# Expert outputs added into four sum rows a token for the last 24 experts, 1 KB weight packets, and identity products in two TensorE waits

## What was changed

- The experts 40 to 63 (`LATER = 40`) no longer write a row of their own for each token and rank. Their scatter adds (`compute_op=ALU.add`) into a new DRAM tensor, `expert_sums`, with four sum rows a token; expert `t` adds to sum row `t % 4`. The rows are cleared ahead of time by two more 2 MB fills. Their row number is one addition instead of four operations, and their weighting moves from VectorE to ScalarE.
- `expert_out` then holds the first 40 experts alone. Its eight tiles are loaded on ScalarE's queue from step 46 on, one each second step, and VectorE adds them up within steps 50 to 65, half a tile a step. After the last experts only the four sum rows (4 MB) are loaded, one MB each, and three additions of 128x2048 and eight of 128x256 stand ahead of the stores.
- An SBUF partition of the gate and up weights holds two neighbouring rows of the matrix, which are 1 KB in one piece (before: rows 128 apart, 512 B each), and the transposes take every second column of the record to match. The late weights are loaded from step 16 on instead of 24.
- `keep_busy` issues products of the identity with itself, 22 after the last logits and 70 ahead of the experts.

```diff
 LATE = 2 * NST
-SUMS = ((0, 1), (1, 3), (3, 5), (5, 7), (7, 8))
+LATER = 40
+NSUM = 4
...
         xg_dram = nc.dram_tensor("dispatched", [NREC + T * TOPK, REC], F32, kind="Internal").ap()
-        yk_dram = nc.dram_tensor("expert_out", [T * TOPK + NREC, DM], F32, kind="Internal").ap()
+        yk_dram = nc.dram_tensor("expert_out", [T * TOPK + NSUM * P * LATER, DM], F32, kind="Internal").ap()
+        ys_dram = nc.dram_tensor("expert_sums", [T * TOPK + NSUM * P + NSUM, DM], F32, kind="Internal").ap()
...
         row = v2(ra(8, U32), 8)
-        yall = v2(big[:, 0:NT * TOPK * DM], NT)
+        yall = v2(big[:, S_END:S_END + NT * TOPK * DM], NT)
+        ysums = v2(big[:, S_END + NT * TOPK * DM:S_END + (TOPK + NSUM) * NT * DM], NSUM)
...
         msc1, msc2, row_done = sem("msc1"), sem("msc2"), sem("row_done")
-        yk_ld = [sem(f"yk_ld{r}") for r in range(5)]
+        yk_ld = [sem(f"yk_ld{r}") for r in range(4)]
+        ysb_later = sem("ysb_later")
         out_done, stored = sem("out_done"), sem("stored")
...
                 sp.dma_start(ykz[:, 2 * j:2 * j + 2], zeros[:, :].unsqueeze(1).to_broadcast([P, 2, 4 * DM])
+                             ).then_inc(zero_done, 16)
+            def fill_sums(j):
+                rows = ys_dram[0:T * TOPK, :].rearrange("(p i r) d -> p i (r d)", p=P, r=TOPK)
+                sp.dma_start(rows[:, 4 * j:4 * j + 4, 0:NSUM * DM], zeros[:, :].unsqueeze(1).to_broadcast([P, 4, NSUM * DM])
                              ).then_inc(zero_done, 16)
...
                     fill_rows(c - 8)
+                if c >= 14:
+                    fill_sums(c - 14)
...
                 dst = big[:, bass.ds(place * SLOTW, 2 * SLOTW)]
-                gu = dst[:, 0:4 * DM].rearrange("p (w g f) -> p w g f", g=2, f=FE)
+                gu = dst[:, 0:4 * DM].rearrange("p (a g w) -> p a g w", g=2, w=ND * FE)
                 for g, w in enumerate((w_gate, w_up)):
-                    sp.dma_start(gu[:, :, g, :], w[bass.ds(e, 2)].rearrange("a (c p) f -> p (a c) f", p=P)
+                    sp.dma_start(gu[:, :, g, :], w[bass.ds(e, 2)].rearrange("a (p c) f -> p a (c f)", c=ND)
                                  ).then_inc(signal, 16)
...
-            FROM = 24
+            FROM = 16
...
-            sp.wait_ge(yd_ps, NE)
-            for r in range(4):
-                sp.wait_ge(scattered[r], 16 * (NE // 4))
-            for i, (lo, hi) in enumerate(SUMS):
-                src = yk_dram[lo * P * TOPK:hi * P * TOPK, :].rearrange("(t p k) d -> p t (k d)", p=P, k=TOPK)
-                sp.dma_start(yall[:, lo:hi, :], src).then_inc(yk_ld[i], 16)
+            for a in range(NSUM):
+                sp.wait_ge(yk_ld[a], 32)
+                sp.wait_ge(scattered[a], 16 * (NE // 4))
+                src = ys_dram[0:T * TOPK, :].rearrange("(t p r) d -> p t r d", p=P, r=TOPK)[:, :, a]
+                sp.dma_start(v2(ysums[:, a], NT), src).then_inc(yk_ld[a], 16)
             for t in range(NT):
...
             pool.iota(tok8[:, :], [[P * TOPK, NT]], base=-1, channel_multiplier=TOPK, **io).then_inc(consts, 1)
-            pool.iota(empty_row[:, :], [[CAP, NE]], base=T * TOPK + 1, channel_multiplier=1, **io).then_inc(consts, 1)
+            pool.iota(empty_row[:, :], [[NSUM * P, NE]], base=0, channel_multiplier=0, **io).then_inc(consts, 1)
             pool.memset(initrec[:, 0:DM], 0.0).then_inc(consts, 1)
...
             pool.memset(initrec[:, DM + TOPK:REC - 1], 0.0).then_inc(consts, 1)
-            pool.memset(initrec[:, REC - 1:REC], -1.0).then_inc(consts, 1)
+            pool.iota(initrec[:, REC - 1:REC], [[1, 1]], base=T * TOPK, channel_multiplier=NSUM, **io).then_inc(consts, 1)
             pool.memset(zeros[:, :], 0.0).then_inc(consts, 1)
...
                     states(k)
-            pool.wait_ge(zero_done, 16 * 8)
+            pool.wait_ge(zero_done, 16 * 10)
...
                     pool.wait_ge(scattered[r % 4], 16 * (2 * q + r // 4))
-                pool.wait_ge(ysb_done, t + 1)
+                later = low >= LATER
+                if later:
+                    pool.wait_ge(ysb_later, t - LATER + 1)
+                else:
+                    pool.wait_ge(ysb_done, t + 1)
                 pool.sem_inc(go, 1)
+                if later:
+                    pool.indirect_dma_start(ys_dram, bass.IndirectOffsetOnAxis(row[:, r], 0), ysb[:, r, :], None,
+                                            compute_op=ALU.add).then_inc(scattered[r % 4], 16)
+                    return
                 pool.indirect_dma_start(yk_dram, bass.IndirectOffsetOnAxis(row[:, r], 0), ysb[:, r, :],
...
-            run_steps(pool, NE, 8, [(0, scatter)])
+            run_steps(pool, NE, 8, [(0, scatter)], cuts=(LATER,))
...
+            def weigh(t, r, q, low):
+                if low >= LATER:
+                    act.wait_ge(yd_ps, t + 1)
+                    act.wait_ge(row_done, t + 1)
+                    act.activation(ysb[:, r], bank(6 + r % 2)[:, 0:DM], ACT.Copy, scale=wsl[:, r]).then_inc(ysb_later, 1)
+            def load_outputs(t, r, q, low):
+                i = (low - LATER - 6) // 2
+                if low % 2 == 0 and 0 <= i < NT:
+                    if i == 0:
+                        for n in range(4):
+                            act.wait_ge(scattered[n], 16 * (LATER // 4))
+                    if i >= 4:
+                        act.wait_ge(yk_ld[i % 4], 16)
+                    src = yk_dram[i * P * TOPK:(i + 1) * P * TOPK, :].rearrange("(p k) d -> p (k d)", k=TOPK)
+                    act.dma_start(yall[:, i], src).then_inc(yk_ld[i % 4], 16)
             act.preload_act_table(ACT.Silu)
-            run_steps(act, NE, 8, [(0, xgT_evac), (1, silu), (2, hT_evac)])
+            run_steps(act, NE, 8, [(0, xgT_evac), (0, load_outputs), (1, silu), (2, hT_evac), (3, weigh)],
+                      cuts=(LATER, LATER + 16))
...
+            def keep_busy(count):
+                for _ in range(count):
+                    mm(M7[:, 0:P], ident[:, :], ident[:, :], True, True)
             for k in range(LAST):
...
                         logits(NB - 1, h)
+                        if h == 1:
+                            keep_busy(22)
                 if 0 <= t - 4 < NU - 3:
...
                 for c in range(ND):
-                    ins = pe.transpose(bank(r % 2)[:, c * P:(c + 1) * P], xg[:, r, c * P:(c + 1) * P], ident[:, :])
+                    ins = pe.transpose(bank(r % 2)[:, c * P:(c + 1) * P], xg[:, r, c:DM:ND], ident[:, :])
                 ins.then_inc(xgT_ps, 1)
...
                     pe.wait_ge(h_done, t - 1)
+                gu = columns(t, r, low, r % 2 * 2 * DM, 2 * DM).rearrange("p (g c f) -> p g c f", g=2, c=ND)
                 for c in range(ND):
-                    ins = mm(bank(2 + r % 2)[:, 0:2 * FE], xgT[:, r % 2, c],
-                             columns(t, r, low, r % 2 * 2 * DM + c * 2 * FE, 2 * FE), c == 0, c == 1)
+                    ins = mm(v2(bank(2 + r % 2)[:, 0:2 * FE], 2), xgT[:, r % 2, c], gu[:, :, c], c == 0, c == 1)
                 ins.then_inc(gu_ps, 1)
...
                 pe.wait_ge(hT_sb, t + 1)
-                if low >= 2:
+                if low >= LATER + 2:
+                    pe.wait_ge(ysb_later, t - LATER - 1)
+                elif low >= 2:
                     pe.wait_ge(ysb_done, t - 1)
...
             pe.wait_ge(pos_used, NT)
+            keep_busy(70)
             pe.wait_ge(ld_pre, 24 * (NSLOT + NMORE))
-            run_steps(pe, NE, 8, [(0, xg_turn), (1, gate_up), (2, h_turn), (3, down)], cuts=(NSLOT + NMORE,))
+            run_steps(pe, NE, 8, [(0, xg_turn), (1, gate_up), (2, h_turn), (3, down)], cuts=(LATER, NSLOT + NMORE))
...
                     dve.wait_ge(scattered[r % 4], 16 * (2 * q + r // 4 - 1))
+                if low >= LATER + 8:
+                    dve.wait_ge(ysb_later, t - LATER - 7)
+                elif low >= 8:
                     dve.wait_ge(ysb_done, t - 7)
-                if low >= 2:
+                if low >= LATER + 2:
+                    dve.wait_ge(msc1, t + LATER - 1)
+                elif low >= 2:
                     dve.wait_ge(msc1, 2 * t - 2)
...
                                          op1=ALU.mult, accum_out=wsl[:, r]).then_inc(msc1, 1)
+                if low >= LATER:
+                    dve.tensor_scalar(row[:, r], xg[:, r, REC - 1:REC], float(r % NSUM + 1), None, ALU.add
+                                      ).then_inc(row_done, 1)
+                    return
                 dve.scalar_tensor_tensor(out=junk[:, ru, 8:16], in0=top_i, scalar=me, in1=rank1[:, :],
...
             def weigh(t, r, q, low):
+                if low >= LATER:
+                    return
                 dve.wait_ge(yd_ps, t + 1)
...
-            run_steps(dve, NE, 8, [(1, gated), (2, rows), (3, weigh)])
-            for t in range(NT):
-                y = yall[:, t]
-                dve.wait_ge(yk_ld[(t + 1) // 2], 16)
-                link(dve.tensor_tensor(y[:, 0:4 * DM], y[:, 0:4 * DM], y[:, 4 * DM:8 * DM], ALU.add))
```

(23 more changed lines are left out.)

## What the kernel has to compute

```python
logits = x2 @ gate_w.T
probs = jax.nn.softmax(logits.astype(jnp.float32), axis=-1)
top_w, top_i = jax.lax.top_k(probs, K)                 # K = 8
...
pos = jnp.sum(jnp.cumsum(onehot, axis=0) * onehot, axis=-1) - 1
valid = pos < C                                        # C = 128 slots an expert
...
xg = jnp.zeros((E * C + 1, d), dtype=x.dtype).at[safe_loc].set(x2[tok])[:E * C]
xg = xg.reshape(E, C, d)                               # E = 64, d = 256
h = jax.nn.silu(jnp.einsum('ecd,edf->ecf', xg, w_gate)) * jnp.einsum('ecd,edf->ecf', xg, w_up)
y = jnp.einsum('ecf,efd->ecd', h, w_down).reshape(E * C, d)
y_tok = y[loc] * flat_w[:, None]
out = jnp.zeros((T, d), dtype=x.dtype).at[tok].add(y_tok)
```

## The kernel as it stood

| | before |
|---|---|
| median of 3 runs | 625.25 us (623.26 to 625.87) |
| the profiled execution | 627.51 us, span 625.8 us |
| TensorE busy | 521.4 us (83%) |
| VectorE busy | 449.9 us (72%) |
| ScalarE busy | 369.4 us (59%) |
| GpSimd busy | 284.7 us (45%) |
| DMA | 96.74 MB, 155 GB/s over the span |
| mean granted TensorE clock | 0.917 |

### Its profile

One profiled execution on the slowest core, in us unless ns is written; L12 is line 12 of the kernel. 1 busy time (PEld: TensorE's weight loads), 2 busy tenths in 40 slices (PEclk: granted clock), 3 DMA queues, 4 the chain that ended last, 5 costly groups with the idle time before them and its releaser, 6 DMA issues. The chain is left out here.

```text
span 625.8 us, 10828 instructions
## 1 busy us (share of the span) xinstructions
PE 521.4 (83%) x2656; PEld 401.3 (64%) x2664; DVE 449.9 (72%) x1397; ACT 369.4 (59%) x998; POOL 284.7 (45%) x289
## 2 busy tenths in 40 slices
PE   7887777778999999999989999999813999999500
PEld 5432443445677887778878789998602888888400
DVE  4559986877979788787676585477530888888658
ACT  2898967647969678695655856656411554545200
POOL 1416544534666466664047127107632455556500
PEclk9877798998999999999999999999955999999855
DMA  7225667555533122200982029302294458986295
GB/s 254 78 75 122 193 173 193 153 172 172 174 102 102 32 77 96 101 2 15 304 241 82 11 69 361 118 1 101 100 318 144 131 158 283 295 270 204 104 398 205
DMA packets 88602, 96.74 MB, mean 155 GB/s; under 512 B 7234, under 2 KB 80602, under 8 KB 87530
## 3 DMA queue, kind: packets, MB, share of 16 engines
q1 hardware_dynamic: 77498, 75.66, 40.2%
q0 software_dynamic: 6144, 17.34, 7.5%
q10 hardware_dynamic: 4912, 3.17, 1.9%
HBM read 60.20 MB, written 35.78 MB: 153 GB/s over the span
## 5 line engine op out<-in xcount | busy, mean ns | idle before, releaser
L985 PE MATMUL ps<-big 128*128 128x256 f32 (+6 forms) x1856 | 434.9, 375 | 29.7 <-DVE ps L1496 9.4
L985 PEld LDWEIGHTS ps<-big 128*128 128x128 f32 (+2 forms) x1864 | 300.8, 182 | 114.0 <-DVE ps L1496 24.1
L615 POOL TENSOR_TENSOR big<-big 128x512 f32<-128x512 f32 x64 | 86.9, 1359 | 123.6 <-DVE big L1505 102.5
L650 POOL DMA_INDIRECT dispatched<-big x64 | 62.7, 980 | 75.1 <-DVE big L1714 41.0
L679 POOL DMA_INDIRECT expert_out<-big x64 | 61.4, 960 | 56.9 <-issue 39.6
L862 ACT ACTIVATE big<-big 128x256 f32<-128x256 f32 x128 | 57.9, 502 | 42.4 <-DVE big L1627 42.4
L1616 DVE CUSTOM_DVE_ANT_0 big<-ps,big 128x256 f32<-128x256 f32 x128 | 49.0, 419 | 33.4 <-PE ps L985 31.0
L851 ACT ACTIVATE big<-big 128x256 f32<-128x256 f32 x128 | 63.4, 499 | 1.0 <-DVE big L1616 0.4
L769 ACT ACTIVATE big<-big 128x255 f32<-128x255 f32 x128 | 56.9, 498 | 1.3 <-issue 0.9
L965 ACT ACTIVATE big<-ps 128x256 f32<-128x256 f32 x64 | 24.6, 384 | 42.1 <-PE ps L1361 41.9
L985 PE MATMUL ps<-big,ident 128*128 128x512 f32 x68 | 44.5, 743 | 1.2 <-POOL big L615 0.9
(11 more groups left out here) (208 smaller groups left out, 650.6 us busy)
## 6 DMA issues: line engine op xcount, KB each, us to landing
dispatched<-initrec SPq DMA_DIRECT2D x8, 1092.0 KB, 9.5
big<-dispatched SPq DMA_DIRECT2D x32, 273.0 KB
big<-state_rows SPq DMA_DIRECT2D x16, 512.0 KB, 5.3
expert_out<-zeros SPq DMA_DIRECT2D x8, 1024.0 KB, 8.0
big<-in_L_ffn_w_gate SPq DMA_DIRECT2D x32, 256.0 KB
big<-in_L_ffn_w_up SPq DMA_DIRECT2D x32, 256.0 KB
big<-in_L_ffn_w_down SPq DMA_DIRECT2D x32, 256.0 KB
big<-expert_out SPq DMA_DIRECT2D x3, 2048.0 KB, 14.0
```

The lines of the kernel that those rows point to most:

```text
L615: pool.tensor_tensor(place, hst[s % 2], c_row(s), ALU.mult).then_inc(prod_done, 1)
L650: pool.indirect_dma_start(xg_dram, bass.IndirectOffsetOnAxis(loc[:, (2 * b + h) % 4, i:i + 1], 0), rec[:, (2 * b + h) % 4, :], None).then_ ...
L985: mm = lambda o, a, b, s, e, **k: pe.matmul(o, a, b, start=s, stop=e, **k)
```

## Expected

The prediction took TensorE to bound the kernel while the experts run, with an unoverlapped tail behind them. Its terms, -21 + 9 + 1 - 2.5, gave -13.5 us and so 612 us, 603 to 622 in 8 of 10 cases.

## Measured

The kernel now needs 0.59% more time.

| | before | after |
|---|---|---|
| median of 5 runs | 624.14 us (623.26 to 625.87) | 628.17 us (625.15 to 629.86) |
| ratio of the times | | 1.0059, 95% interval 1.0034 to 1.0083 |
| span of the profiled execution | 625.8 us | 623.2 us |
| DMA over the span | 96.74 MB, 155 GB/s | 105.18 MB, 169 GB/s |
| mean granted TensorE clock | 0.917 | 0.948 |

The change makes the kernel slower by 0.6%. The profiled execution of after is the fastest of its five (625.15 us), that of before (627.51 us) is slower than each of its five, so the two traces show a span 2.6 us shorter where the medians are 4 us apart the other way. The traces tell where the time went within one execution; the medians decide what a change is worth.

What follows compares the result with a forecast made beforehand.

Steps and rivals of the forecast that it cites:

- a tail shorter by 21 us: After the last landing: about 11 us instead of 32, with 5 us for the last MB and three earlier sum rows alongside.
- 9 us given back on VectorE: Steps 50 to 65: old sums make VectorE the bound, about 2.2 us a step against 1.65, costing 9 us.
- 1 us for slower landings: Scatters of the last 24 experts: an adding scatter lands more slowly, 1 us added in all.
- 2.5 us gained by the identity products: TensorE's wait from 460.9 to 479.4 us: products at full clock halve the first four products' 2.07 us, saving about 2.5.
- the DMA queues beside the experts: Last expert steps: loading 8 MB competes with records and scatters, said to point the same way as VectorE's loss; no size.
- The named way to slower: Last 24 experts: late adding scatters outlast four in flight, 2.6 us each instead of 1.65, 632 us; chance of slower 0.08.

## Looking back

### Why the prediction was wrong

**What happened.** The time rose from 624.14 to 628.17 us; the prediction was 612 us, from a tail shorter by 21 us, 9 us given back on VectorE, 1 us for slower landings and 2.5 us gained by the identity products. The main cause of the miss is that the change fills the DMA queues twice, beside the last experts and again in the tail. With the 8 MB load cut to one eighth the changed kernel took 616.37 us; with plain scatters in place of adding ones as well it took 613.5 us. That this last time lies near the forecast is luck: VectorE cost less than forecast, and the tail more.

**The step that failed most: the DMA queues beside the experts.** The prediction gave the 8 MB that move into the last steps one sentence, that their competition "points the same way", and no price. Their price is the largest of all: 12 us by the ratios, with the load cut to an eighth. After the change the DMA share from 545 to 590 us is 1.05, the load of an expert pair's records, which lands in 4.3 us when the big load is cut, takes 8 to 10 us, and three such loads stand in the chain that the end waited for. TensorE waits 8.3 us for records in all. With plain scatters in place of adding ones it still waits 9.7 us for them. The trace before had a part of the warning. From 545 to 590 us its DMA share was 0.67, which leaves 238 us of engine time on 16 engines. An estimate: the weights that are now loaded earlier give back about 134 us (2.36 of the 5.77 MB on a queue that took 45.4%), the 8 MB took 334 us (46.4%), and adding scatters cost 70 us a MB more than plain ones, over 200 us for 24 of them. So over 530 us of work meet about 370 us of free time. The Trainium skill, DMA: Bandwidth & Descriptors, section "Queues, rings and completion order", says that each DMA engine takes turns between the queues that have work, a packet at a time. The trace agrees in direction: the records' load, on its own queue, slows by about two when the 8 MB stand on ScalarE's queue.

**Right in sum, wrong in cause: VectorE.** The prediction put 9 us on VectorE, at 2.2 us a step. The stretch from the first to the last expert did grow by 8.2 us, but VectorE was not the cause, so that agreement is luck: with its additions cut to eight columns the kernel took 626.9 us, no different. Only when the load was cut did VectorE set the pace, at 1.89 us a step against about 1.64, which over 16 steps is at most 4 us and not 9. The estimate of the gaps was too high.

**Mis-sized: the adding scatters.** The prediction added 1 us for all of them. They cost about 7 us by the ratios and 5 us by the plain medians: with plain writes in their place the changed kernel took 623.36 us. There are two parts. GpSimd spends 1.55 us on each and 0.3 us between two, against 0.96 us for a plain one, so that its shortest interval of 1.86 us is longer than TensorE's step of 1.64 us. In the trace after, 8.2 us pass from the last product to the start of the last scatter, against 2.5 us before. And they hold the DMA engines: from 545 to 590 us, with the large load cut, the scatters' queue takes 50.7% of 16 engines for 3.26 MB, where the plain scatters of before took 21.5% for 3.70 MB. That is 112 us of engine time a MB against 42. How the 5 to 7 us divide between the two parts was not measured. The Trainium skill, DMA: Bandwidth & Descriptors, section "SWDGE vs HWDGE vs iDMA", says that a DMA that accumulates has to be issued from GpSimd; by that, this cost can't be moved to another engine's queue. No run here tried to.

**The named way to slower was nearer than its chance of 0.08 says.** It had the adding scatters land so late that the four allowed in flight no longer cover it, 2.6 us for each instead of 1.65, and 632 us; the measured 628.17 us is nearer to that than to 612. At GpSimd's own pace four in flight cover 4 x 1.86 = 7.4 us, but beside the 8 MB load the adding scatters took 9.2 us to land (median of the four landings that the trace after has, 6.8 to 9.5 us) and started 2.3 us apart. With the load cut to an eighth they started 1.89 us apart. In the trace after, GpSimd waited 2.5 us for landings, 5.7 us for ScalarE, whose input comes late when TensorE waits for records, and 9.0 us for something that the profile does not name. With VectorE's additions cut GpSimd waited 7.2 us for landings, and with the identity products left out 9.2 us; in these two traces the chain itself runs through landings of up to 11.3 us. So late records and late landings both hold the last experts. With the load cut to an eighth TensorE has no wait for records from 540 us on, and GpSimd waits 0.9 us for landings. Which of them comes last differs from trace to trace. The rival did not have GpSimd's own 1.86 us.

**Mis-sized: the tail.** The prediction had 11 us from the last landing to the end, with 5 us for the last MB of the sum rows, and let the first three load "beside it" for nothing. It was 14.0 us, with 7.77 us for the last MB. And the four MB of 1 KB rows took 16.6 us from the first issue at 600.4 us; they begin while the last scatters are in flight and delay these: the last landing took 7.15 us, against 2.40 us before the change. With only an eighth of the first three rows loaded the last landing took 3.86 us and the last MB 5.35 us, and the kernel took 622.03 us, 6 us less. So of the 10.9 us that the traces miss of the forecast, 3 us stand behind the last landing and 8 us ahead of it.

**Right locally, not seen at the end: the identity products.** They keep TensorE's granted clock at 1.00 from 460 to 480 us, where it was 0.50 without them, and the first experts finish 2.2 us sooner. But later the DMA queues set the pace. Leaving them out gave 628.71 us, the same within the interval.

**What stays open.** The traced executions of before and after differ by -2.6 us in span and the medians by +4.0. In the three traces with the full load and adding scatters, and identity products in place, the experts took 111.9, 112.1 and 113.2 us; with the products out it was 117.7, with plain scatters 117.4, and without the full load 103.9 and 105.2. The runs spread over 5 us (625.15 to 629.86) with the load and over 1.3 us (615.69 to 616.96) without. It looks as if the median's missing time lies in longer waits for records and landings in the slower executions, but no slower execution of the changed kernel itself was traced. In the two traces of 117 us one wait for records lasted over 5 us, and the granted clock was 0.83 from 560 to 580 us, against 1.00 in the trace after; after that wait, with plain scatters, four products took 1.71 us instead of 0.87, so a long wait costs more than its own length. The 1 KB weight rows, the earlier loads of the late weights and the 4 MB of fills that clear the sum rows had no run of their own.

### What to carry to other kernels

Work moved from a tail to stand beside the steady state has to be priced on every resource it uses there, the DMA engines included: read their share in that very stretch (0.67 here, with 9.5 MB), add the bytes that arrive, and look at what small, urgent load shares the engines; here a record load that takes 4.3 us without the big load took 8 to 10 us and was no longer covered. A limit on how many stores may be in flight belongs in the same sum: four adding scatters in flight cover 7.4 us, and their median landing took 9.2 us. Loads that are "hidden" beside the last stores delay those stores. A gain at the head of a stage, such as a faster clock, counts only if the same engine still sets the pace at the stage's end.

### What the runs showed of the hardware

- An adding indirect DMA of 128 rows of 1 KB took GpSimd 1.55 us, a plain one 0.96 us.
- Adding ones held the DMA engines for 112 us a MB (50.7% of 16 engines in 45 us for 3.26 MB, three of 25 scatters plain), plain ones for 42 (21.5% for 3.70 MB). Beside the whole 8 MB load it was 92 us (32.8% for 2.58 MB, three of 20 plain).
- The last adding scatter landed in 3.86 us with little beside it and in 7.15 us beside the sum rows' loads; a plain one in 2.40 us alone and in 6.67 us beside them. Most of the slow last landing was the neighbours and not the addition. Beside the 8 MB load the median of four adding ones was 9.2 us.
- Identity products in TensorE's wait held its granted clock at 1.00 from 470 to 480 us, where it was 0.50 without them; the first four products after the wait took 1.13 us against 2.07.
- The transposes over every second column of the record ran at TensorE's steady pace: from 520 to 540 us it was busy 20.00 us with 111 instructions after, 19.64 us with 108 before.
